# A Chebyshev graph layer on one core: the second use of each matrix piece is moved next to its first, and buffer slots change hands

## The diff under test

A "next" product came after the "cur" product of two pieces later (`LAG = 2`); now it comes straight after the "cur" product of its own piece. Split slots go from seven to five and raw slots from eight to twelve, in the same memory. `AHEAD`, how many pieces ahead of "cur" the splits are issued, is 4 before and after.

```diff
-RAW_SLOTS = 8
-SPLIT_SLOTS = 7
-LAG = 2
+RAW_SLOTS = 12
+SPLIT_SLOTS = 5
+LAG = 0
 AHEAD = SPLIT_SLOTS - 1 - LAG
```

## What the kernel has to compute

```python
# layer 0
A = a * adj, with (1 - a) added on the diagonal
x = layernorm(x + relu(((1 / rowsum(A)) * A @ x) @ W.T + b))
# layer 1, K = 5 Chebyshev terms
t0, t1 = x, adj @ x
for _ in range(2, 5):
    t0, t1 = t1, 2 * (adj @ t1) - t0      # each term is kept
x = layernorm(x + einsum('kni,kio,k->no', all terms, theta, coeff))
```

## Where the time went without the edit

| what | value |
|---|---|
| time, median of 3 (lowest to highest) | 989.62 us (988.76 to 990.25) |
| profiled execution, its own time | 988.77 us |
| profiled execution, span of the trace | 987.0 us |
| mean granted TensorE clock, share of full | 0.997 |
| TensorE matmuls busy | 970.6 us (98%) |
| VectorE busy | 673.4 us (68%) |
| ScalarE busy | 415.4 us (42%) |
| chain that ended last: TensorE, DMA, VectorE, ScalarE | 95%, 2%, 1%, 1% |
| read from HBM | 222.76 MB, 228 GB/s over the span |

### Its profile

One profiled execution on the slowest core, in us unless ns is written; L12 is line 12 of the kernel. 1 busy time (PEld: TensorE's weight loads), 2 busy tenths in 40 slices (PEclk: granted clock), 3 DMA queues, 4 the chain that ended last, 5 costly groups with the idle time before them and its releaser, 6 DMA issues.

```text
span 987.0 us, 12355 instructions
## 1 busy us (share of the span) xinstructions
PE 970.6 (98%) x4112; PEld 743.2 (75%) x4112; DVE 673.4 (68%) x828; ACT 415.4 (42%) x482; POOL 16.7 (2%) x15
## 2 busy tenths in 40 slices
PE   7999999999999999999999999999999999999997
PEld 3455676777787788888878888887888888877785
DVE  5999888898896665555465555455665555478985
ACT  1132323242354444344344444344443344357874
POOL 0000000000000000000000000000000000000000
PEclk9999999999999999999999999999999999999998
DMA  9987766645574666665656665655656666669992
GB/s 342 388 273 253 252 233 226 235 184 209 209 262 150 234 196 210 212 204 201 194 198 229 206 201 198 206 199 184 233 195 203 212 203 197 207 212 316 409 382 91
DMA packets 67069, 225.68 MB, mean 229 GB/s; under 512 B 7232, under 2 KB 11584, under 8 KB 67008
## 3 DMA queue, kind: packets, MB, share of 16 engines
q1 hardware_dynamic: 62784, 222.79, 65.5%
q10 hardware_dynamic: 4224, 2.10, 0.7%
HBM read 222.76 MB, written 2.10 MB: 228 GB/s over the span
## 4 chain that ended last, share of the span: by engine, by line
PE 95%; DMA 2%; DVE 1%; ACT 1%; SPq 0%; issue 0%; DVEq 0%; ACTq 0%
PE p_cur L612 16%; PE p_cur L614 16%; PE p_cur L613 16%; PE p_cur L597 11%; PE p_next L612 10%; PE p_next L614 10%; PE p_next L613 10%; PE p_cur L624 3%; DMA raw<-a_pieces 2%; PE p_turn L668 2%; PE p_first L679 1%; PE p_rows L634 1%; PE p_deg L645 1%; ACT a_hi L324 1%; DVE a_lo L417 0%; ACT nat L337 0%
## 5 line engine op out<-in xcount | busy, mean ns | idle before, releaser
L417 DVE TENSOR_TENSOR a_lo<-raw,a_hi 128x1024 fp32r<-128x1024 f32 x344 | 414.4, 1225 | 231.3 <-ACT a_hi L324 226.7
L324 ACT ACTIVATE a_hi<-raw 128x1024 fp32r<-128x1024 f32 x344 | 353.7, 1055 | 327.6 <-PE p_next L614 295.2
L612 PE MATMUL p_cur<-a_hi,v_hi 128*128 128x512 f32 x684 | 282.4, 413 | 0.0
L614 PE MATMUL p_cur<-a_hi,v_lo 128*128 128x512 f32 x684 | 266.8, 390 | 0.0
L613 PE MATMUL p_cur<-a_lo,v_hi 128*128 128x512 f32 x684 | 266.4, 390 | 0.0
L612 PE MATMUL p_next<-a_hi,v_hi 128*128 128x512 f32 x448 | 186.9, 417 | 0.1
L614 PE MATMUL p_next<-a_hi,v_lo 128*128 128x512 f32 x448 | 174.9, 390 | 0.0
L613 PE MATMUL p_next<-a_lo,v_hi 128*128 128x512 f32 x448 | 174.4, 389 | 0.0
L613 PEld LDWEIGHTS p_cur<-a_lo,v_hi 128*128 128x128 f32 x684 | 128.5, 188 | 33.7 <-issue 8.4
L612 PEld LDWEIGHTS p_cur<-a_hi,v_hi 128*128 128x128 f32 x684 | 128.5, 188 | 33.6 <-issue 8.7
L614 PEld LDWEIGHTS p_cur<-a_hi,v_lo 128*128 128x128 f32 x684 | 128.3, 188 | 27.5
(11 more groups left out here) (69 smaller groups left out, 288.1 us busy)
## 6 DMA issues: line engine op xcount, KB each, us to landing
raw<-a_pieces SPq DMA_DIRECT2D x416, 512.0 KB, 4.3
yt<-x_nat SPq DMA_DIRECT2D x8, 256.0 KB, 10.4
vt<-x_t SPq DMA_DIRECT2D x8, 256.0 KB, 4.3
out<-nat ACTq DMA_DIRECT2D x8, 256.0 KB, 8.0
th<-theta SPq DMA_DIRECT2D x1, 320.0 KB, 10.7
wt<-w_t SPq DMA_DIRECT2D x1, 64.0 KB, 11.0
bb<-b SPq DMA_DIRECT2D x1, 64.0 KB, 10.6
al<-alpha SPq DMA_DIRECT2D x1, 0.5 KB, 9.5
```

Source lines behind the costliest of these rows:

```text
L324: nc.scalar.activation(a_hi[:, slot(i), :], raw[:, i % RAW_SLOTS, :], ACT.Copy).then_inc(hi_ready, 1)
L417: nc.vector.tensor_tensor(a_lo[:, slot(i), :], raw[:, i % RAW_SLOTS, :], a_hi[:, slot(i), :].bitcast(F32), ALU.subtract).then_inc(lo_ready, 1)
L612: nc.tensor.matmul(bank[:], vh, hi, start=starts and t == 0, stop=False)
L614: ins = nc.tensor.matmul(bank[:], vl, hi, start=False, stop=ends and t == PT - 1)
```

## On the chip

Change in run time: +1.3%.

The changed kernel takes 1002.1 us (median of 4, 1001.03 to 1002.13) against 989.19 us for the kernel before in the same comparison: a ratio of 1.0127, 95% interval 1.0112 to 1.0142, so 12.9 us slower. The traced executions differ by 13.3 us (span 1000.3 against 987.0). The granted clock is the same, 0.997.

A forecast was written before the change was run, and what follows sets the result against it. The prediction took TensorE to bound the kernel: 12.6 us of lost cover less 1 us from raw slots, given as 11 us and damped to 10, made 1000 us, range 991 to 1007, with a 0.79 chance of slower.

The forecast's parts named there:

- TensorE is the bound: Whole kernel: TensorE is busy for 970.6 of 987 us, so every new wait is paid in full.
- The second step of sweeps 1 to 3: First "next" product there stands right behind the turn: 1.4 us, or about 2 with VectorE's join; three times 1.8, 5.4 us.
- The "first" projection of sweep 0: In the second to fourth step it falls straight ahead of its use: about 3.5 us lost together.
- The start of sweep 1: Two products fewer lie over the layer norm, where TensorE already waits 0.8 us for its last link: 2.7 us lost.
- The longer raw queue: Direct products at the start: twelve raw slots gain 1 us of 6.5 us waits, as transfers already fill the DMA time.
- the strongest way to the other side: Start limited by slots, closings hidden behind own products: up to 6 of 6.5 us return, near 985 us; faster 0.11.
- Five split slots: Paired pieces: no cost, a slot being freed four pieces ahead of its use before and after; shallower in the last sweep.
- the starts of sweeps: Starts of sweeps 2 and 3, and the last sweep with shallower split slots, add perhaps 1 us.
- damped to 10: Whole sum: 11 us of loss cut to 10, since some stalls may find the split chain already delayed.

## Looking back

### Why the prediction was right, and where it was mis-sized

The main cause of the slowdown is lost cover at the closing of a few steps: about 15 of 224 "next" products now stand right behind the chain (turn by TensorE's transposes, high part by ScalarE, low part by VectorE) that makes the vector they read, or no longer lie over the layer norm at the start of sweep 1. Five of them wait 8.0 us for the low part. With the lag taken from only 15 products at these closings, and everything else left as before, the kernel took 1000.64 us against 989.45. With the lag taken from all products and the slots left as before it took 998.06 us; with the lag given back to those 15 and two more, 986.79 us. The prediction of 1000 us, slower, held: 1002.1 us was measured, against 989.19. Point by point:

- *TensorE is the bound, and each new wait is paid in full.* Right. Its waits grew from 9.7 to 20.8 us and its span by 13.3 us; the rest, 2.3 us, is more recorded busy time, of which 1.8 us are by estimate the part of the new waits that their rows leave out (matmuls start every 0.23 us but are recorded for 0.39, and a wait is counted from the recorded end).
- *The second step of sweeps 1 to 3 costs three times 1.8, 5.4 us.* Right: three waits of 1.50 us for the low part and three of 0.40 us for the join (VectorE's sum that finishes the vector block) are 5.7 us. The second kind comes from the five split slots and not from the order: with no lag and seven slots it is gone.
- *The "first" projection of sweep 0 costs 3.5 us in its second to fourth step, being straight ahead of its use.* The size is right, the place only in part. In the third step it is so, and the wait is 1.50 us. In the second a product lies between, but VectorE begins the low part only at 66.83, behind a column sum (64.58 to 66.90), though the high part was ready at 64.96; the wait is 1.94 us. In the fourth a product lies between and covers the chain.
- *The start of sweep 1 loses 2.7 us.* Too much. The waits there grew from 1.2 to 2.6 us, by 1.4. The forecast took all the cover there to be used. But before the change the low part was ready at 318.23, and the term that its reader's block begins with started at 320.33; this slack of 2.1 us took up part of the lost cover.
- *The longer raw queue gives back 1 us, or, as the strongest way to the other side, up to 6 us.* It gave nothing: the wait for raw pieces was 6.5 us before and 6.4 after, and with eight raw slots in place of twelve the changed kernel took 1002.34 us. The ground given for a small gain, that transfers fill the start, fits: in both kernels the DMA engines are busy for eight to nine tenths of the first three fortieths of the span. The rows show a second ground. Up to 12.55 us the first pieces were issued without a wait for a slot; then one issue took 2.81 us, and the eleventh piece went out at 15.41 us, against 14.88 before. Which of the two bounds the start was not tried.
- *Five split slots cost nothing in the paired pieces, and perhaps 1 us elsewhere together with the starts of sweeps.* This term was mis-sized. A slot does come free four pieces ahead of its use before and after. But taking away the lag with seven slots frees slots two pieces earlier, and that is worth something, because VectorE works in the order of its list. The split of a piece further ahead stands there ahead of the join of the step just finished, so when its slot comes free late, the join is late too. In the second step of sweep 2, with seven slots and no lag, that split ended at 513.60, the join began at 513.51, and the turn did not wait; with five slots the split began only at 514.30 and ended at 515.52, the join began at 515.45, and the turn waited 0.40 us. The Trainium skill ("PSUM — Partial Sum Buffer", section "Engine vs sequencer instructions") says that the queues of ScalarE and VectorE are strict FIFO; this trace agrees, by those two starts. With no lag, five slots in place of seven cost 4.3 us (1002.34 against 998.06). Of these, 3.0 us are waits that rows name: 1.2 us for the join ahead of a turn, 1.2 us ahead of an added term, 0.6 us in the last sweep; with the 0.16 us that each of these seven rows leaves out by the estimate, they are 4.1 us.
- *The sum is 12.6 less 1, or 11 us, damped to 10.* 12.6 less 1 is 11.6. The damping, for stalls hidden by a late split chain, did not come: the late splits added waits.

So the balance is: no lag with seven slots is by itself worth 2.7 us (986.79 against 989.45), as long as the few products at the closings keep theirs; taking it from these costs 11.3 us; giving up two split slots costs 4.3 us; four raw slots do nothing that can be told. These steps lead from one kernel to the next, so they add to 12.9 us by construction. What checks them is the kernel in which the 15 products alone lost their lag: 11.2 us (8.7 to 12.4 by its single runs) where the balance has 11.3. The forecast had the mechanism and the main cost right. That it came so close is in part luck. It left out the first of these terms and held the third for little, which together make 1.6 us where it had at most 1; and its 1.3 us too much at the start of sweep 1 were offset by a gain of 1 us and a damping, neither of which came.

### What to carry to other kernels

A delay between making work and using it is cover, and it is needed only where a chain through other engines ends: look for the few places where the reader stands right behind the chain, keep the distance there, and drop it elsewhere to free buffers. Where an engine works through a list in order, a late buffer harms not only the work that needs it but also the urgent short work behind it. More buffers help only if the wait is for a buffer: in a start where the transfers already ran most of the time, four more slots left the wait at 6.4 us against 6.5.

### What the runs showed of the hardware that was not expected

With slots free, the issue of a transfer itself became the wait. The timeline of the kernel before at the start, SyncE's issues of the sixth `yt` block and of two pieces after it (start us, us from the start of the first to the end of the last):

```profile
13.45 1.38 SPq L275 DMA_DIRECT2D yt<-x_nat  x1
14.88 1.54 SPq L276 DMA_DIRECT2D raw<-a_pieces  x2
```

The same of the changed kernel, where the first twelve pieces need no slot to come free:

```profile
10.71 0.98 SPq L276 DMA_DIRECT2D raw<-a_pieces  x1
11.73 0.78 SPq L285 DMA_DIRECT2D vt<-x_t  x1
12.55 2.81 SPq L275 DMA_DIRECT2D yt<-x_nat  x1
15.41 1.54 SPq L276 DMA_DIRECT2D raw<-a_pieces  x2
```

Issues that before these rows took 0.4 to 0.6 us in nearly all cases now took 0.98, 0.78 and 2.81 us (1.38 us for the last of these in the kernel before), so the next pieces left 0.53 us later than before and not earlier. In the chains of the two kernels a piece issued then took 11.09 us (before) and 10.96 us (after) to land. What makes the issue longer was not tried.

A wait can cost more than its row says, through the clock. In the traces of two kernels, the one with no lag and the slots of before and the one in which 15 products alone lost their lag, TensorE stood idle for 1.93 us ahead of a "next" product in the second step of sweep 0 and went on, at 66.36 and 67.87 us. About 1 us later the granted clock fell: its mean is 0.52 of full from 67.50 to 70.95 us in the first and from 68.60 to 72.05 us in the second, so close to the lower of the two levels (1.2 of 2.4 GHz), and matmuls started every 0.43 us in place of 0.23. From the end of the wait to the next "next" product passed 5.22 us in both. In the changed kernel the same wait, 1.94 us, was followed by a clock of 1.00, and the same work took 3.63 us. So the fall cost 1.6 us on top of the wait, in these two traces. What decides whether it comes was not tried.
